# Order and queue of the first loads in a ViT tower with a quantised attention and a routed FFN

### What is the reference?

```python
def fq_weight(w):                       # 255 levels, one scale a row
    scale = max((max(w, 0) - min(w, 0)) / 255, EPS)
    ...
h = patches(x) @ tok_W + tok_b          # 16 patches of 16*16*3 = 768 values
h = concatenate([cls_tok, h])           # (64, 17, 192)
a = layernorm(h)
qkv = fq_act(a @ fq_weight(w_qkv).T + b_qkv)
...                                     # 12 heads, integer log softmax
h = h + fq_act(o @ fq_weight(w_proj).T + b_proj)
e = argmax(softmax(layernorm(h) @ Ws + bs))
h = h + prob_max * (gelu(layernorm(h) @ W1[e] + b1[e]) @ W2[e] + b2[e])
```

### Which lines change?

The load of the embedding weights moves from ScalarE's queue to SyncE's, behind the first half of the images. The second half of the images is issued next, and the two loads of attention weights last. All waits stay as they are.

```diff
             load_images(0)
+            sp.dma_start(tokw_sb, tok_w.rearrange("(c p) d -> p c d", p=128)).then_inc(tokw_in, 16)
+            load_images(1)
             sp.dma_start(w_row[0:HALF, 0:6, :], w_qkv.rearrange("(c p) d -> p c d", p=HALF)).then_inc(w_in, 16)
             sp.dma_start(w_row[0:HALF, 6:8, :], w_proj.rearrange("(c p) d -> p c d", p=HALF)).then_inc(w_in, 16)
-            load_images(1)
 ...
         @block.scalar
-            act.dma_start(tokw_sb, tok_w.rearrange("(c p) d -> p c d", p=128)).then_inc(tokw_in, 16)
             act.dma_start(tokb_row[:, :], tok_b.partition_broadcast(128)).then_inc(tokb_in, 16)
```

### What does the profiler show before the change?

How to read it: one execution, slowest core, us unless ns; L and a number is a source line. 1 busy time by engine, 2 the same in 40 slices (tenths; PEclk the granted TensorE clock), 3 DMA queues, 4 the chain that set the end, 5 groups by cost and what they waited for, 6 DMA issues and landing times.

```text
span 258.2 us, 4515 instructions
## 1 busy us (share of the span) xinstructions
PE 195.7 (76%) x1583; PEld 177.4 (69%) x1584; DVE 164.7 (64%) x434; ACT 114.9 (44%) x158; POOL 43.0 (17%) x64
## 2 busy tenths in 40 slices
PE   3899755969988944287945133988899999999990
PEld 3899742545788944276942033977899999999990
DVE  0287846689879989979587898943244344344221
ACT  1458182575597899997107410005122222222210
POOL 8401021000000000000000003570113113113112
PEclk9999996897955555579555555899999999999998
DMA  7979999920000000000009200125200000000000
GB/s 242 337 213 214 218 228 305 328 83 0 3 0 1 3 0 0 0 3 3 0 3 261 111 0 0 41 80 153 85 3 15 21 15 6 1 15 15 30 8 0
DMA packets 15521, 19.65 MB, mean 76 GB/s; under 512 B 1320, under 2 KB 13289, under 8 KB 15249
## 3 DMA queue, kind: packets, MB, share of 16 engines
q1 hardware_dynamic: 12944, 17.00, 23.9%
q0 software_dynamic: 1184, 1.69, 2.0%
q10 hardware_dynamic: 1376, 0.75, 1.1%
HBM read 16.14 MB, written 4.03 MB: 78 GB/s over the span
## 4 chain that ended last, share of the span: by engine, by line
PE 47%; ACT 20%; DVE 18%; DMA 6%; issue 5%; POOL 3%; DVEq 0%; POOLq 0%; ACTq 0%
PE ps L714 15%; PE ps L725 11%; PE ps L537 7%; PE ps L484 5%; ACT area_d L1432 4%; DMA area_d<-in_L_tok_W_dram 4%; ACT area_a L1419 4%; PE ps L620 3%; ACT area_c L1352 2%; POOL slots L415 2%; DVE area_c L301 2%; DVE small L892 2%; DVE small L893 2%; ACT area_c L1356 2%; DVE area_a L964 2%
## 5 line engine op out<-in xcount | busy, mean ns | idle before, releaser
L714 PE MATMUL ps<-area_a 96*128 96x128 f32 (+1 forms) x384 | 45.7, 274 | 1.2 <-issue 0.7
L714 PEld LDWEIGHTS ps<-area_a 96*128 96x128 f32 (+1 forms) x384 | 44.2, 191 | 1.7 <-issue 1.0
L725 PE MATMUL ps<-w_sb,area_a 128*128 x192 | 33.7, 326 | 0.0
L725 PEld LDWEIGHTS ps<-w_sb,area_a 128*128 128x128 f32 x192 | 30.9, 190 | 0.0
L537 PE MATMUL ps<-area_c,w_t 96*96 96x512 bf16 (+1 forms) x108 | 22.4, 376 | 8.3 <-DVE area_c L886 8.3
L1522 ACT ACTIVATE area_a<-ps 128x768 f32<-128x768 f32 x16 | 13.0, 812 | 35.3 <-PE ps L714 35.3
L425 POOL DMA_INDIRECT out_dram<-area_a x16 | 17.7, 1106 | 61.9 <-DVE area_a L1246 61.9
L1241 DVE TENSOR_TENSOR area_a<-ps,area_c 128x192 f32<-128x192 f32 x16 | 5.7, 357 | 31.0 <-PE ps L725 31.0
L537 PEld LDWEIGHTS ps<-area_c,w_t 96*96 96x96 bf16 x108 | 12.1, 141 | 18.1 <-DVE area_c L886 9.0
L603 PE MATMUL ps<-identb,area_a 96*102 96x96 bf16 x128 | 11.1, 257 | 13.0 <-ACT area_d L1432 10.7
L603 PEld LDWEIGHTS ps<-identb,area_a 96*102 96x102 bf16 x128 | 9.7, 170 | 14.4 <-ACT area_d L1432 11.6
(11 more groups left out here) (230 smaller groups left out, 364.9 us busy)
## 6 DMA issues: line engine op xcount, KB each, us to landing
w_sb<-in_L_ffn_W_dram SPq DMA_DIRECT2D x2, 2304.0 KB
w_sb<-in_L_ffn_W_dram SPq DMA_DIRECT2D x6, 768.0 KB, 11.8
area_a<-in_x_dram SPq DMA_DIRECT2D x2, 1536.0 KB, 10.1
slots<-area_c SPq DMA_DIRECT2D x1, 1568.0 KB, 8.2
area_a<-slots SPq DMA_DIRECT2D x1, 1176.0 KB, 6.2
area_c<-in_L_ffn_b_dram SPq DMA_DIRECT2D x1, 768.0 KB, 8.9
area_d<-in_L_tok_W_dram ACTq DMA_DIRECT2D x1, 576.0 KB, 10.4
area_d<-in_L_attn_w_qkv_dram SPq DMA_DIRECT2D x1, 432.0 KB, 9.5
```

What stands on the lines that cost most here:

```text
L714: mm = pe.matmul(ps[:, 2 * k + f // 3, (f % 3) * 128:(f % 3 + 1) * 128], w1_tile[k][0:p, c, f * 128:(f + 1) * 128], xg_t[k][0:p, c, :], st ...
L725: mm = pe.matmul(ps[:, 4 + k, 0:C], h_t[k][:, f, :], w2_sb[:, bass.ds(e, 1), f, :], start=f == 0, stop=f == FC - 1)
```

### How long did it take before?

| | |
|---|---|
| median of 3 executions | 257.36 us (257.26 to 261.19) |
| the profiled execution: time, span | 259.98 us, 258.2 us |
| granted TensorE clock, mean of the span | 0.817 |
| busy: PE, DVE, ACT, POOL | 76%, 64%, 44%, 17% |
| share of the 16 DMA engines, 3 to 14 us | 0.86 to 1.12 in each microsecond |
| the same, 14 to 15 and 15 to 16 us | 0.80, 0.11 |

### What happened to the run time?

The edit cost 2.3% of the run time.

The changed kernel took 264.41 us (median of 6, 262.73 to 266.57), and the kernel before, with three more executions beside it, 260.06 us (median of 6, 257.26 to 263.79). The ratio is 1.0228 with a 95% interval of 1.013 to 1.0326. The change is slower; by how much is known only to within these two. Some executions of every kernel come out slower than its others, by up to 2.5%, so the medians here are of all executions and the ratios of the faster ones alone, and the median of before moved from 257.36 to 260.06 us with three more executions.

A forecast was written before the change was run, and what follows sets the result against it. TensorE was taken as the limit in the first 16 us, with the weight chain deciding when normalised tokens are turned; +0.95 - 0.3 = about +0.6 us gave 257.9 us, range 256.6 to 259.8 us.

The forecast's parts named there:

- the direction: First 16 us: the change makes the kernel slower, by about +0.6 us on the path.
- the chain: VectorE's two attention-weight reductions, scales, ScalarE rounding, integers, copy of turned weights TensorE awaits: little slack, decides when tokens are turned.
- the 0.3 us that the forecast allowed: Small waits inside the weight chain, expected to disappear as transposes come 0.67 us earlier; estimated 0.3 us gain.
- whatever load stands last lands where the last load landed before: Initial loads: same bytes, DMA engines nearly full, so attention weights land at about 15.6 us; reduction 0.9 to 1.0 us later.
- The sum: Path through the weight chain: +0.95 us for the late reduction, -0.3 us for vanished waits, about +0.6 us.
- a landing one microsecond later than assumed: Unfavourable case for the last load, landing a microsecond after the assumed time: about 259 us.
- The busy share: First loads: DMA engines were already nearly full, so the last load lands at about 15.6 us as before.
- the gain of 0.67 us at the embedding: Embedding matmuls on TensorE: the 0.67 us wait for embedding weights vanishes, gaining up to 0.67 us there.
- A delay of 0.6 us: Net path effect: +0.95 us late reduction less 0.3 us vanished waits; later stages only move along.

### Why was the prediction wrong?

**The cause.** The changed kernel loses time because VectorE's first reduction of the attention weights waits for them: it starts at 17.70 us instead of 14.65 us, and the first qkv matmul at 44.01 us instead of 41.50 us, 2.5 us or 1% of the time (in a second profile 17.60 and 44.81 us). With all loads in their old order and only that reduction held to 17.41 us, the kernel took 265.05 us, beside 264.08 us for the changed kernel and 262.14 us for the one before. With the attention weights moved from the end of SyncE's queue to the head of ScalarE's and the rest of the change kept, it took 261.7 us beside 260.46 us, a ratio of 1.0005 (0.9951 to 1.0059).

The large FFN weights, which SyncE loads once the first loads are all in, also started later in the changed kernel, at 17.75 instead of 15.62 us. That isn't what costs: with the reduction held they started at 16.10 us and the loss was the same, and with only the embedding weights moved to SyncE's queue they started at 17.95 us and the ratio was 1.0056 (1.0003 to 1.0109).

**Right: the direction and the chain.** The forecast was that the weight chain on VectorE and ScalarE, not the embedding, sets when the normalised tokens can be turned, and that a late landing passes through it with little slack. It does: 3.05 us at its head became 2.53 us at the copy of the turned weights. So 0.52 us were taken up, near the 0.3 us that the forecast allowed, but by luck: its reason was that the first transposes of the patches would come 0.67 us earlier, and they came 0.89 us later (9.17 against 8.28 us). The 0.5 us went between the rounding on ScalarE (3.06 us late) and the integers on VectorE (2.51 us late).

**Wrong, and decisive: whatever load stands last lands where the last load landed before.** The sum assumed that the same bytes take the same time in any order, and put the reduction at about 15.6 us, 0.95 us late. It started at 17.70 us, 3.05 us late; a landing one microsecond later than assumed had been priced at about 259 us, and it was 2.1 us later. The bytes are the same, but the rate isn't. All three weight loads consist of rows of 768 bytes. Before, the embedding weights and the attention weights ran side by side on two queues. After, everything large shares one queue, and at its end the attention weights run alone. DMA queues and packets from 8 to 10 us, before (q1 is SyncE's queue, q10 ScalarE's):

```profile
DMA packets 753, 0.56 MB, mean 281 GB/s; under 512 B 21, under 2 KB 753, under 8 KB 753
q10 hardware_dynamic: 377, 0.28, 56.8%
q1 hardware_dynamic: 376, 0.28, 54.3%
```

The same view from 14 to 16 us, after:

```profile
DMA packets 501, 0.37 MB, mean 185 GB/s; under 512 B 19, under 2 KB 501, under 8 KB 501
q1 hardware_dynamic: 501, 0.37, 105.2%
```

Two queues together moved 753 packets in 2 us, one alone 501, and the DMA engines read as fully busy both times. A second profile of the changed kernel has 188 GB/s in the same stretch; with only the embedding weights moved, SyncE's queue alone moved weights at 214 GB/s from 10 to 11 us, so one queue was a quarter to a third slower than two. The busy share was the forecast's argument that nothing could be lost; it says that packets are under way, not how many finish. The 576 KB of attention weights take 0.59 MB / 185 GB/s = 3.2 us at the rate of one queue and 0.59 / 281 = 2.1 us at that of two, an estimated difference of 1.1 us. Another 0.9 us had been lost at the start, where the first images landed at 8.55 us instead of 7.63 us. That these two add up to nearly the whole 2.1 us doesn't show that they are the whole account, because part of the early loss was made up: by 8 us the changed kernel had moved 1.74 MB and the one before 2.08 MB, by 14 us 4.02 and 4.18 MB. How the 2.1 us divide was not tested.

Three more kernels bear on it. With only the embedding weights moved, and so again everything large on one queue, the last load was in at 17.92 us. With the embedding weights left on ScalarE's queue and the attention weights last on SyncE's, it was in at 15.76 us, and the two kinds of weights ran together at 267 GB/s. With the two kinds paired the other way round (attention weights at the head of ScalarE's queue), it was in at 16.50 us, 0.9 us late, though 4.21 MB had moved by 14 us, about as much as before; why it was late there is open.

The Trainium skill, page "DMA: Bandwidth & Descriptors", section "Issuing engines are not separate DMA queues", says that initiating DMAs on several engines "will only save the time on the sequencer it takes to initiate the DMA". These traces don't agree for rows of 768 bytes: 281 GB/s with two queues at work against 185 GB/s with one; here the measurement decides.

**Wrong, and small: the gain of 0.67 us at the embedding.** The wait for the embedding weights did vanish, but the matmuls started at 11.17 us instead of 11.36 us, a gain of 0.19 us; in the second profile of the changed kernel they started at 11.73 us, which is no gain at all. The forecast took the first images to land no later than before (7.63 us). They landed at 8.55 us, behind the end of the warm-up matmuls at 8.30 us, and the transposes began at 9.17 us instead of 8.28 us. The DMA view from 5 to 8 us shows the difference. Before:

```profile
DMA packets 696, 1.10 MB, mean 366 GB/s; under 512 B 16, under 2 KB 646, under 8 KB 646
q1 hardware_dynamic: 346, 0.83, 72.0%
q10 hardware_dynamic: 350, 0.27, 29.1%
```

After:

```profile
DMA packets 314, 0.86 MB, mean 287 GB/s; under 512 B 98, under 2 KB 254, under 8 KB 254
q1 hardware_dynamic: 156, 0.80, 71.0%
q10 hardware_dynamic: 158, 0.06, 9.2%
```

The two queues move nearly equal numbers of packets (346 and 350, 156 and 158). With the embedding weights gone from it, ScalarE's queue begins with the 96 KB of the embedding bias and smaller loads, and the share of the 16 DMA engines over these 3 us is 0.80 instead of 1.01. The size of the packets alone doesn't explain it: 98 packets are under 512 bytes, but none of them falls between 5 and 7 us, and in these 2 us the share was already 0.79 against 0.96. In all profiles the first images came late (8.46 to 8.55 us) where ScalarE's queue began with the small loads, and in time (7.51 to 7.71 us) where it began with a weight load. That these small loads are the cause fits but wasn't tried alone.

**The size of the time.** A delay of 0.6 us was forecast; with the measured landing the same sum gives 3.05 - 0.52 = 2.5 us. Another 2.7 us of the miss are not the change's: the median of before was 257.36 us when the forecast was made and 260.06 us beside the changed kernel. And the first comparison shows 4.35 us between medians, about 2 us more than the delay of the qkv product. In the profiled pair that rest goes with a lower granted clock: 1.63 us at the first FFN tile and 1.69 us in the last qkv matmuls, less 1.0 us in the attention stage and about 0.5 us recovered ahead of the last qkv matmuls, together 1.8 us. It isn't fixed: in the second profile of the changed kernel the last qkv matmuls took 11.29 us, as before the change. At the FFN the granted clock was 1.00, the level of 2.4 GHz, from 180 to 190 us before and 0.83 on average after, behind the same kind of idle stretch on TensorE. The same 0.83 from 180 to 190 us stands in the profile of the kernel with the attention weights on ScalarE's queue, whose ratio was 1.0005, so the lower clock there isn't tied to the late weights. Whether the shift by 2.5 us makes these stretches more frequent was not settled.

### What carries over to other kernels?

When loads are reordered, sum their time by what runs beside what, not by bytes: the weights here, in rows of 768 bytes, lost a quarter to a third of their rate when they were alone on one queue, so pair such loads across queues, and put last on a queue what is awaited last. A load that moves back should be checked against the first in-order instruction that waits for it, even if its data is needed much later: here 2.5 of the 3.05 us by which VectorE's reduction was late reached the qkv product. And where executions of one kernel spread by 2%, a change of 1% is read from the start of fixed later instructions, and in more than one profile, rather than from one pair of medians: in the two profiles of the changed kernel the copy of the turned weights began at 32.96 and 32.85 us, the first qkv matmul at 44.01 and 44.81 us.

### What did the runs show of the hardware?

- Rows of 768 bytes from DRAM: 185 GB/s on one hardware queue (250 packets per us), 281 GB/s on two (377 per us), at a DMA share of 1.05 and 1.11. In other profiles it was 188 and 214 GB/s on one queue, and 267 GB/s on two.
- While both hardware queues have work, they move nearly equal numbers of packets in every profile, whatever the packets' length (from 4 to 5 us before the change 32 packets with 0.39 MB on SyncE's queue, 30 with 0.02 MB on ScalarE's), so a queue of short rows gets few bytes beside one of long rows. With both image halves ahead on SyncE's queue, the embedding weights, issued at 0.80 us on ScalarE's, kept TensorE waiting until 14.98 us; with the attention weights between the halves, until 11.36 us.
- The first images, first on their queue in every kernel, landed 0.75 to 1.0 us later when the other queue began with the 96 KB of the embedding bias and smaller loads instead of a weight load of 432 or 576 KB. The cause was not isolated.
